# Cross attention and quantised feed-forward on one core: squares of both halves as one group of column tiles behind the products by heads

## The diff under test

Before, each half of the squares has a TensorE step of its own, both in the `tb` banks behind turns. After, for every batch but the last, one group of four matmuls stands in `a_part`, right behind the products by heads of the following batch: column tile k takes 256 columns of sq and writes rows 32k to 32k + 31 of `kl`, columns 512 to 767. ScalarE copies the row once (256 columns) instead of twice (128 columns), SyncE stores it with one pattern over four partitions, and the next logits of k wait for that copy (`ss_left`). The squares leave the order of the `tb` banks; the last batch keeps two groups (`sl`). The lists of steps of all engines are laid out anew; the lists of the loop are shown for TensorE, ScalarE and VectorE.

```diff
@@ -30,35 +30,35 @@
 
 
 T_ORDER = (
-    ("qT", 0, 0), ("ss", 0, -1), ("qT", 1, 0), ("qT", 2, 0), ("ss", 1, -1), ("kT", 0, 1), ("kT", 1, 1),
-    ("qT", 3, 0), ("kT", 2, 1), ("kT", 3, 1), ("qT", 4, 0), ("kT", 4, 1), ("kT", 5, 1), ("qT", 5, 0),
-    ("kT", 6, 1), ("kT", 7, 1), ("qT", 6, 0), ("xT", 0, -1), ("qT", 7, 0), ("xT", 1, -1),)
...
-PER = {"qT": 8, "ss": 2, "kT": 8, "xT": 2}
+PER = {"qT": 8, "kT": 8, "xT": 2, "sl": 0}
...
 
                 def ss_store(d):
                     if live(t, d) and not last(t, d):
-                        sp.wait_ge(taken["ss"], nth(2, t, d, 2))
-                        sp.dma_start(ss_d.rearrange("(e g n) -> g e n", e=2, g=4),
-                                     nrm[0:P:32, 0:2 * P].rearrange("g (e n) -> g e n", e=2)).then_inc(ss_out, 16)
+                        sp.wait_ge(ss_left, nth(1, t, d, 1))
+                        sp.dma_start(ss_d.rearrange("(g n) -> g n", g=4), nrm[0:P:32, 0:QUART]).then_inc(ss_out, 16)
 
                 def ss_load(d):
                     if live(t, d) and not last(t, d):
...
@@ -424,6 +426,7 @@
                                 pe.wait_ge(ident_set, 1)
                             pe.wait_ge(c_lo_done, nth(1, t, d, 1))
                             wait(pe, a_scaled, 1, t, d - 1, 1)
+                            wait(pe, ss_left, 1, t, d - 2, 1)
                         wait(pe, k_exp, 4, t, d, j)
                         w = slice(j * P, (j + 1) * P)
                         for half in range(2):
...
@@ -454,6 +459,12 @@
                             mm = pe.matmul(kl[r, (h // 2) * P:(h // 2 + 1) * P], m_s[:, h * DH:(h + 1) * DH],
                                            pT[:, h * P:(h + 1) * P], start=True, stop=True)
                         mm.then_inc(a_ready, 1)
+                        if not (isinstance(t, int) and t + d == 0):
+                            pe.wait_ge(sq_done, nth(2, t, d - 1, 2))
+                            for k in range(4):
+                                mm = pe.matmul(kl[32 * k:32 * k + 32, HALF:HALF + QUART], ones_p[:, 0:32],
+                                               sq[:, k * QUART:(k + 1) * QUART], start=True, stop=True)
+                            mm.then_inc(ss_ready, 1)
 
                 def out_half(half, d):
                     if live(t, d):
@@ -470,23 +481,21 @@
                                               qT_hi[:, half, j, :], qT_lo[:, half, j, :], j == 0, j == JC - 1)
                         mm.then_inc(out_ready, 1)
 
-                def squares(half, d):
-
-                    if live(t, d):
+                def squares_last(half, d):
+
+                    if last(t, d):
                         pe.wait_ge(sq_done, nth(2, t, d, half + 1))
-                        bank = bank_for("ss", half, d)
+                        bank = bank_for("sl", half, d)
                         for k in range(4):
                             n = slice(half * HALF + k * P, half * HALF + (k + 1) * P)
-                            if last(t, d):
-                                mm = pe.matmul(bank[:, k:k + 1], sq[:, n], ones_p[:, 0:1], start=True, stop=True)
-                            else:
-                                mm = pe.matmul(bank[32 * k:32 * k + 32, 0:P], ones_p[:, 0:32], sq[:, n], start=True, stop=True)
-                        mm.then_inc(turned["ss"], 1)
+                            mm = pe.matmul(bank[:, k:k + 1], sq[:, n], ones_p[:, 0:1], start=True, stop=True)
+                        mm.then_inc(turned["sl"], 1)
 
                 def spread_last(half, d):
 
                     if last(t, d):
                         pe.wait_ge(a_scaled, nth(1, t, d, 1))
+                        pe.wait_ge(ss_left, nth(1, t, d - 1, 1))
                         pe.wait_ge(diag_done, 4 * half + 4)
                         for k in range(4):
                             n = slice(half * HALF + k * P, half * HALF + (k + 1) * P)
...
                 else:
-                    m_part(1, 3, 0); ffn(1, -2); ffn(2, -2); a_part(0); q_log(4, 0); turn_q(0, 0)
-                    squares(0, -1); out_half(1, -1); k_log(0, 1); turn_q(1, 0); ffn(3, -2); ffn(4, -2)
-                    turn_q(2, 0); squares(1, -1); q_log(5, 0); k_log(1, 1); turn_k(0, 0, 1); turn_k(0, 1, 1)
-                    ffn(5, -2); ffn(6, -2); ffn(7, -2); q_log(6, 0); turn_q(3, 0); q_log(7, 0); ffn(8, -2)
-                    turn_k(1, 0, 1); ffn(9, -2); turn_k(1, 1, 1); k_log(2, 1); turn_q(4, 0); m_part(0, 0, 1)
-                    m_part(0, 1, 1); m_part(0, 2, 1); m_part(0, 3, 1); ffn(10, -2); turn_k(2, 0, 1)
-                    q_log(0, 1); k_log(3, 1); turn_k(2, 1, 1); turn_q(5, 0); out_half(0, 0); turn_k(3, 0, 1)
-                    q_log(1, 1); turn_k(3, 1, 1); ffn(11, -2); turn_q(6, 0); ffn(12, -2); ffn(13, -2)
-                    ffn(14, -2); ffn(15, -2); m_part(1, 0, 1); m_part(1, 1, 1); turn_x(0, -1); q_log(2, 1)
-                    q_log(3, 1); turn_q(7, 0); ffn(0, -1); turn_x(1, -1); m_part(1, 2, 1)
+                    m_part(1, 3, 0); ffn(1, -2); out_half(1, -1); q_log(4, 0); a_part(0); turn_q(0, 0)
+                    ffn(2, -2); turn_q(1, 0); k_log(0, 1); q_log(5, 0); turn_q(2, 0); ffn(3, -2); ffn(4, -2)
+                    ffn(5, -2); k_log(1, 1); turn_k(0, 0, 1); turn_k(0, 1, 1); ffn(6, -2); ffn(7, -2)
+                    q_log(6, 0); turn_q(3, 0); ffn(8, -2); q_log(7, 0); turn_k(1, 0, 1); turn_k(1, 1, 1)
+                    k_log(2, 1); ffn(9, -2); m_part(0, 0, 1); m_part(0, 1, 1); m_part(0, 2, 1)
+                    m_part(0, 3, 1); turn_k(2, 0, 1); ffn(10, -2); k_log(3, 1); turn_k(2, 1, 1); q_log(0, 1)
+                    turn_q(4, 0); ffn(11, -2); turn_q(5, 0); q_log(1, 1); ffn(12, -2); ffn(13, -2)
+                    turn_k(3, 0, 1); out_half(0, 0); turn_k(3, 1, 1); q_log(2, 1); ffn(14, -2); ffn(15, -2)
+                    turn_q(6, 0); m_part(1, 0, 1); turn_x(0, -1); m_part(1, 1, 1); q_log(3, 1); turn_q(7, 0)
+                    turn_x(1, -1); ffn(0, -1); m_part(1, 2, 1)
...
@@ -661,7 +669,8 @@
                 def leave_out(half, d):
                     if live(t, d):
                         act.wait_ge(out_ready, nth(2, t, d, half + 1))
-                        wait(act, turned["ss"], 2, t, d - 1, half + 1)
+                        if half == 0:
+                            wait(act, ss_ready, 1, t, d - 1, 1)
                         if half == 0 and isinstance(t, int) and t + d == 0:
                             act.wait_ge(w_spread, PAIRS)
                         nc.scalar.activation(sq[:, halves(half)], ob[:], ACT.Square, bias=bo_c[:]).then_inc(sq_done, 1)
@@ -673,12 +682,11 @@
                         nc.scalar.activation(o1[:, halves(half)], ob[:], ACT.Identity,
                                              bias=bg_c8[:], scale=g_c8[:]).then_inc(o1_done, 1)
 
-                def row(half, d):
+                def row(d):
                     if live(t, d) and not last(t, d):
-                        act.wait_ge(turned["ss"], nth(2, t, d, half + 1))
-                        if half == 0:
-                            wait(act, turned["xT"], 2, t, d - 1, 2)
-                        nc.scalar.copy(nrm[:, half * P:(half + 1) * P], bank_of(t, "ss", half, d)[:, 0:P]).then_inc(taken["ss"], 1)
+                        act.wait_ge(ss_ready, nth(1, t, d, 1))
+                        wait(act, turned["xT"], 2, t, d - 1, 2)
+                        nc.scalar.copy(nrm[:, 0:QUART], kl[:, HALF:HALF + QUART]).then_inc(ss_left, 1)
 
                 def diag_last(half, d):
                     if last(t, d):
...
                 else:
-                    hi_x(1, -2); copy_m(1, 0); exp_q(2, 0); row(0, -1); hi_q(0, 0); exp_q(3, 0)
-                    leave_out(1, -1); hi_a(0); hi_q(1, 0); exp_k(0, 1); row(1, -1); hi_q(2, 0); hi_ct(1)
-                    exp_q(4, 0); hi_k(0, 0, 1); hi_k(0, 1, 1); exp_k(1, 1); hi_q(3, 0); hi_k(1, 0, 1)
-                    exp_q(5, 0); hi_k(1, 1, 1); exp_q(6, 0); hi_q(4, 0); norm_x(0, 1); exp_k(2, 1)
-                    norm_x(1, 1); copy_m(0, 1); hi_k(2, 0, 1); hi_k(2, 1, 1); exp_k(3, 1); hi_q(5, 0)
-                    exp_q(7, 0); hi_k(3, 0, 1); hi_k(3, 1, 1); hi_q(6, 0); leave_out(0, 0); exp_q(0, 1)
-                    norm_x1(-1); hi_c(2); hi_x(0, -1); hi_q(7, 0); exp_q(1, 1)
+                    copy_m(1, 0); hi_x(1, -2); hi_ct(1); exp_q(2, 0); leave_out(1, -1); row(-1); hi_q(0, 0)
+                    exp_q(3, 0); hi_q(1, 0); exp_k(0, 1); hi_q(2, 0); exp_q(4, 0); norm_x(0, 1); hi_k(0, 0, 1)
+                    exp_k(1, 1); hi_k(0, 1, 1); hi_q(3, 0); hi_k(1, 0, 1); hi_k(1, 1, 1); exp_q(5, 0); hi_a(0)
+                    exp_k(2, 1); norm_x(1, 1); hi_k(2, 0, 1); exp_q(6, 0); hi_k(2, 1, 1); copy_m(0, 1)
+                    exp_k(3, 1); hi_q(4, 0); hi_q(5, 0); hi_c(2); exp_q(7, 0); exp_q(0, 1); hi_k(3, 0, 1)
+                    hi_k(3, 1, 1); leave_out(0, 0); norm_x1(-1); hi_q(6, 0); hi_x(0, -1); hi_q(7, 0)
+                    exp_q(1, 1)
 
...
@@ -867,9 +873,9 @@
 
```

(176 more changed lines are left out.)

222 lines of the change are left out of this document (59 added, 163 removed), and 23 rows, old and new, of tables (T_EDGE, T_ORDER).

## What the kernel has to compute

```python
def _L0_xattn_ref(q, k, v, Wq, Wk, Wv, Wo, bo, g):
    ...
    qh = jax.nn.softmax(qh, axis=-2) * SCALE
    kh = jax.nn.softmax(kh, axis=-1)
    context = jnp.einsum('bhdn,bhen->bhde', kh, vh)
    out = jnp.einsum('bhde,bhdn->bhen', context, qh)
    out = out.reshape(b, HIDDEN, -1)
    out = jnp.einsum('bcn,oc->bon', out, Wo) + bo[None, :, None]
    norm = jnp.maximum(jnp.sqrt(jnp.sum(out * out, axis=1, keepdims=True)), 1e-12)
    return out / norm * g * np.sqrt(DIM)
...
x = x + _L0_xattn_ref(_layernorm(x, axis=-1), ctx_4096, ctx_4096, ...)
x = x + _L0_ffn_ref(_layernorm(x, axis=-1), ...)   # einsum('bsi,oi->bso', x, w) + bias
return x
```

## Baseline

| what | value |
| --- | --- |
| time, median of 3 runs | 1465.49 us (1464.91 to 1465.73) |
| profiled execution, its own time | 1464.55 us |
| its span in the trace | 1462.8 us |
| TensorE matmul busy | 1435.0 us, 98% of the span |
| TensorE weight load busy | 1180.8 us, 81% |
| VectorE busy | 1242.7 us, 85% |
| ScalarE busy | 948.1 us, 65% |
| GpSimd busy | 851.5 us, 58% |
| the chain that ended last | TensorE 94%, VectorE 2%, ScalarE 1% |
| mean granted TensorE clock | 0.996 of full speed |

### Profiler output for the unedited kernel

The page is one execution under the profiler, slowest core; times in us unless marked ns, Lnnn a source line. Parts: engine busy times, 40 slices in busy tenths (PEclk is TensorE's granted clock), DMA queues, the critical chain, the costliest instruction groups (busy, mean ns, idle before and its releaser), DMA issues.

```text
span 1462.8 us, 27808 instructions
## 1 busy us (share of the span) xinstructions
PE 1435.0 (98%) x8752; PEld 1180.8 (81%) x8752; DVE 1242.7 (85%) x2161; ACT 948.1 (65%) x1628; POOL 851.5 (58%) x790
## 2 busy tenths in 40 slices
PE   7899999999999999999999999999999999999998
PEld 4578888888888888888888888888888888888876
DVE  6998888888888888888888888888888888888872
ACT  5686667666667666667666667666667666667642
POOL 4666555665555665555666555666555656555652
PEclk9899999999999999999999999999999999999999
DMA  4122221222221222221222221222221222221212
GB/s 140 51 88 73 73 87 59 85 101 89 84 86 58 86 101 88 85 86 58 86 101 86 86 86 58 86 101 86 86 86 58 86 101 86 86 86 58 73 73 73
DMA packets 73102, 120.92 MB, mean 83 GB/s; under 512 B 13148, under 2 KB 47188, under 8 KB 73076
## 3 DMA queue, kind: packets, MB, share of 16 engines
q1 hardware_dynamic: 73076, 120.59, 23.9%
HBM read 103.54 MB, written 17.03 MB: 82 GB/s over the span
## 4 chain that ended last, share of the span: by engine, by line
PE 94%; DVE 2%; ACT 1%; issue 1%; POOL 1%; DMA 0%; SPq 0%; DVEq 0%; POOLq 0%; ACTq 0%
PE tb L389 17%; PE ob L237 9%; PE ob L239 8%; PE ob L238 8%; PE yb L237 8%; PE yb L239 8%; PE yb L238 8%; PE ql L237 5%; PE kl L237 4%; PE kl L238 4%; PE kl L239 4%; PE ql L238 4%; PE ql L239 4%; PE kl L454 2%; PE tb L483 2%
## 5 line engine op out<-in xcount | busy, mean ns | idle before, releaser
L1065 POOL TENSOR_TENSOR qs<-qs,q_rz 128x512 f32<-128x512 f32 x256 | 294.2, 1154 | 211.5 <-DVE q_rz L823 211.3
L631 ACT CAST kT_hi<-tb 128x512 fp32r<-128x512 f32 x256 | 147.3, 589 | 138.5 <-PE tb L389 137.8
L237 PE MATMUL yb<-wT_hi,xT_hi 128*128 128x512 f32 x504 | 214.1, 425 | 0.7 <-DVE xT_lo L920 0.6
L609 ACT CAST qT_hi<-tb 128x512 fp32r<-128x512 f32 x256 | 150.3, 587 | 95.8 <-PE tb L389 95.8
L829 DVE TENSOR_TENSOR qT_lo<-tb,qT_hi 128x512 fp32r<-128x512 f32 x256 | 173.2, 677 | 44.4 <-ACT qT_hi L609 44.4
L239 PE MATMUL yb<-wT_hi,xT_lo 128*128 128x512 f32 x504 | 198.9, 395 | 0.0
L238 PE MATMUL yb<-wT_lo,xT_hi 128*128 128x512 f32 x504 | 198.3, 394 | 0.0
L841 DVE TENSOR_TENSOR kT_lo<-tb,kT_hi 128x512 fp32r<-128x512 f32 x256 | 173.7, 680 | 21.3 <-ACT kT_hi L631 20.1
L805 DVE TENSOR_REDUCE q_max<-ql 128x8 f32<-128x512 f32 x256 | 171.9, 672 | 18.7 <-PE ql L239 18.5
L818 DVE TENSOR_REDUCE q_rz<-qs 128x8 f32<-128x512 f32 x256 | 173.2, 677 | 8.0 <-ACT qs L615 7.9
L1084 POOL TENSOR_TENSOR xn_lo<-xa,xn_hi 128x512 fp32r<-128x512 f32 x64 | 84.2, 1315 | 153.8 <-ACT xa L697 153.8
(11 more groups left out here) (121 smaller groups left out, 3452.1 us busy)
## 6 DMA issues: line engine op xcount, KB each, us to landing
cx<-in_ctx_dram SPq DMA_DIRECT2D x32, 512.0 KB, 3.3
xa<-in_x_dram SPq DMA_DIRECT2D x32, 512.0 KB, 3.6
cx<-in_ctx_t_dram SPq DMA_DIRECT2D x32, 512.0 KB, 3.8
x1b<-in_f_bias_dram SPq DMA_DIRECT2D x32, 512.0 KB, 4.6
xr<-in_x_dram SPq DMA_DIRECT2D x32, 512.0 KB, 3.2
nrm<-rn_rows SPq DMA_DIRECT2D x31, 512.0 KB, 3.5
out_dram<-x1b SPq DMA_DIRECT2D x31, 512.0 KB, 2.7
xr<-in_q_t_dram SPq DMA_DIRECT2D x4, 256.0 KB, 4.5
```

Of the source, the lines that this page charges most:

```text
L237: pe.matmul(dst, w_hi, m_hi, start=start, stop=False)
L1065: nc.gpsimd.tensor_tensor(v, v, q_rz[:, i % 4, :].unsqueeze(2).to_broadcast([P, HEADS, DH]), ALU.mult).then_inc(q_scaled, 1)
```

## Expected

TensorE was taken to bound the kernel: 1.12 - 0.50 = 0.62 us per batch, times 31, is 19 us off 1465.5, so 1446.5, plus a little for waits: 1448 us, range 1441 to 1459.

## Measured

The kernel now needs 0.61% less time.

The changed kernel takes 1456.28 us (median; 1455.91 to 1456.53), against 1465.2 us for the kernel before in the same comparison: a ratio of 0.9939, with a 95% interval of 0.9922 to 0.9956. That is 8.9 us less, half of the 17.5 us that were forecast, and inside the range. The span fell from 1462.8 to 1454.5 us; TensorE is again busy in 98% of it. One execution of the kernel before, beside the last two experiments, took 1761.59 us at a mean granted clock of 0.753 and is left out of the comparisons.

A forecast was written before the change was run, and what follows sets the result against it.

The forecast's parts named there:

- The main cause of the gain: In every batch, one group of four 256-column squares matmuls behind the products by heads replaces two groups behind turns, shortening TensorE's list.
- the size of the gain per step: Per batch, two groups of squares cost 1.12 us and the one new group 0.50 us, so 0.62 us is gained.
- the slow exit: Behind the products by heads: their 1.02 us and 0.43 us for the next product already pay the new group's exit.
- the bound that was given: The one group of squares behind the products by heads was estimated at 0.4 to 0.57 us, say 0.5.
- "times 31": Every batch with the new group gains alike: 0.62 us times 31 is 19 us, giving 1446.5 us.
- waits from the new order: A little added for waits in the newly ordered lists, taking the forecast from 1446.5 to 1448 us.
- The forecast rival: Logits of k wait for VectorE's scaling or ScalarE's row copy, 0.7 us late per batch: about 1469 us; slower given 0.06.
- the rest of TensorE's work: TensorE's work other than the squares stays the same; laying turns side by side or apart changes nothing.

The follow-up runs named there:

- the last two experiments: Changed kernel with filler products in eight of TensorE's longest early waits, 1447.11 us; and the changed kernel again without edit on the same chip, 1453.74 us.

## Looking back

### Why the prediction was right, and where half of the gain went

The kernel got faster by 8.9 us (1465.2 to 1456.28 us), where 17.5 us were forecast; the range of 1441 to 1459 us held the time. The cause of the gain and its direction were right; two terms of the sum were off, and both made the forecast gain too large.

**The main cause of the gain is as forecast.** TensorE sets the time of every step of the loop, and the sums of squares cost it less as one group of four column tiles of 256 columns than as two groups of 128. With the squares taken out of the kernel before, a step took 1.05 us less; with them taken out of the changed kernel, 0.59 us less. The difference, 0.46 us a step, is 12.4 us over the 27 steps of the loop that were compared; the new lists took back 0.4 us of it (0.02 us a step), and 12.0 us of gain are measured there.

**Of it, grouping is the larger part and the place the smaller.** With one group of 256 columns in the old lists, behind a turn, a step took 0.30 us less than before. The other 0.15 us of the 0.46 is the place behind the products by heads: one group of 256 columns costs 0.74 us a step behind a turn and 0.59 us there. In the chain four tiles take 0.36 us for 128 columns and 0.57 us for 256, so the tiles run beside each other. The Trainium skill says the same ("TensorE: Matmul & The Clock Gate", section "Measured speedup vs the span model"): a pack of tiles takes about the time of one matmul and some 4 ns for each further tile. The trace agrees that they overlap: eight instructions of 391 ns lie within 0.64 us.

**First step that missed: the size of the gain per step.** The prediction said that two groups cost 1.12 us and one behind the products by heads 0.50 us, 0.62 us apart. The runs give 1.05 and 0.59. The idea was that the slow exit from such a group is paid already by the products by heads, and this held: the turn (transpose) that now stands behind takes 0.59 us with the squares and 0.59 us without them, against 0.44 us elsewhere. The error was in the working: the 0.56 us for a group of 256 columns was 0.36 + 0.2 us and held no exit, so there was nothing to take off for it, and yet 0.50 us was chosen. In the chain the group adds 0.57 us, the upper end of the bound that was given. It also pays its entry there: the weight load of the group starts 0.17 us behind the last one of the products by heads, as it does behind a turn. The Trainium skill ("TensorEngine Tiling (Array Packing)", section "Key Properties") says that a change of the tiling mode drains TensorE; the products by heads use tiles of 64 columns and the squares of 32, and that gap of 0.17 us is in line with it. 0.62 instead of the measured 0.44 us a step is 5 of the 9 us that are missing.

**Second step that missed: "times 31", with little added for waits from the new order.** The prediction let every batch gain alike and added 1.5 us for waits. Outside the 27 steps of the loop nothing was gained on the whole. The end took 1.9 us less. The beginning, up to the fourth products by heads, lost 5.5 us in one trace of the changed kernel and 2.4 us in a second one, once their new place is taken off. With the squares left out of both kernels it still lost 2.4 us, so the new order of the steps costs that much without them. In the first trace TensorE is idle for 3 us more of the first 180 us than in the kernel before. Behind waits such as one of 2.60 us for the exponentials of k, at 56 us, it works at the lower of its two clocks: behind 27 products of 512 columns the next starts 0.40 to 0.45 us later instead of 0.23, against 17 in the kernel before, and the granted clock of these 180 us is 0.94 against 0.97. With filler products in eight of those waits the clock of that stretch was 0.99 and the changed kernel took 1447.1 us, against 1453.7 us without them on the same chip (clock 0.96). So the lower clock costs the changed kernel time. How much of its loss against the kernel before is the clock's is not shown, as the kernel before was not run with fillers. The Trainium skill ("TensorE: Matmul & The Clock Gate", section "What's actually happening") calls the throttled state the default, which activity releases; the traces agree, with full clock through the whole loop and lower clock only behind waits.

**What did not explain it.** With the steps up to the first products by heads put back into the old order the kernel took 1454.7 us, within the spread of the changed one, and by the second products by heads the lead was gone. Which later part of the beginning makes the waits was not singled out.

**What held.** The forecast rival, logits of k that wait for VectorE's scaling or for the copy of the row, did not come about: in the step looked at, the scaling was done 1.31 us and the copy 1.05 us ahead of them, and TensorE is busy for 1219.79 of the 1220 us from 180 to 1400 us. VectorE scaled 0.1 us behind the products by heads instead of 1.8 us, since a maximum of later logits no longer stands ahead of it. Laying the steps of the loop out anew cost 0.02 us a step, so the rest of TensorE's work did stay the same.

### What to carry to other kernels

Where TensorE sets the pace, price a small float32 group by taking it out of the loop and reading the length of a step. What counts is what it adds beside its new neighbours. An exit that a neighbour pays already saves something only against a price that had the exit in it: the group cost 0.74 us a step where it paid its own exit and 0.59 us where it did not. Here one wide column-tiled group beat two narrow ones: doubling the columns took the group from 0.36 to 0.57 us, and the second group's entry and exit went away. And look at the beginning by itself when the lists change: a steady gain of 12 us was cut by 5.5 us there in one trace and by 2.4 us in another, and filler work in the waits gave back 6.6 us.

### What was not expected of the hardware

The lower clock at the start is worth a good part of the change itself. One and the same kernel took 1452.4 to 1455.9 us in four executions, at mean granted clocks of 0.995 down to 0.991, and its fourth products by heads start at 178.21 us in one trace and at 175.11 us in another, so the 5.5 us lost in the beginning were 2.4 us there. Ten more 256-column and 39 more 512-column products, whose results are thrown away, made it 6.6 us shorter, where the change itself brought 10 us on that chip. The fillers did not shorten the wait for ScalarE itself: at the wait for the exponentials of k, TensorE waited 2.61 us without them, and with them it ran 2.33 us of fillers and waited 0.53 us. What they changed is the work between the waits: the products behind this one started 0.23 us apart instead of 0.43, and the turn that ends the wait started at 53.38 us instead of 57.45.
